# First layer of a four-layer graph network on one Trainium2 core: one block for the items' lists and the first normalisation, and a pick in steps of eight tiles

## The chip, the cores and the metric

The kernel runs on one core of one Trainium2 chip. The metric is the device time of one execution in microseconds (us); the median of three runs of the kernel before is 1856.59 us (1855.64 to 1858.67). The core has five engines that run side by side and wait for each other through semaphores: PE (TensorE, matmuls), DVE (VectorE), ACT (ScalarE), POOL (GpSimd) and SP (SyncE, which here only issues DMAs). Sixteen DMA engines move data between HBM and the on-chip memory.

## The reference

Four graph layers follow each other on 3125 nodes with 256 features and 53125 edges, each behind a layer norm and added to its input. The change touches only what comes before and inside layer 0, a GAT convolution with two outputs:

```python
h = jnp.maximum(_layernorm(x, axis=-1), 0.0)
...
z = feat @ W                      # 256 -> 2
el = z @ attn_l
er = z @ attn_r
e = jax.nn.leaky_relu(el[edge_src] + er[edge_dst], NEG_SLOPE)
m = jax.ops.segment_max(e, edge_dst, num_segments=N)
ex = jnp.exp(e - m[edge_dst])
denom = jax.ops.segment_sum(ex, edge_dst, num_segments=N)
alpha = ex / denom[edge_dst]
out = jax.ops.segment_sum(alpha[:, None] * z[edge_src], edge_dst, num_segments=N)
```

Edges are sorted by destination. Layers 1 to 3 (a GCN, a small attention, a GATv2) use the same edge lists and come later.

## The kernel before

Nodes lie in 25 tiles of 128. The sorted edges are cut into 440 *items*: an item is a tile of 128 edges whose destinations lie in one node tile. The program is a row of blocks (`nc.Block()`); within a block each engine has its own list of instructions, and all engines meet at the block's end, SP included, which waits there for its DMAs. The order on each engine is the order in which the code issues, so nothing else schedules.

**Block 1 (L249 to L378), the items' lists.** SP loads `tile_starts` and the node features `x` (six DMAs, L252 to L262). DVE counts, PE sums (L367), DVE finds the node tile of every item (`tile_of`, L322) and the group of edges (`group_i`, L324). SP stores `tile_of` (L267), waits until that has landed and reads it back to all partitions (L269). POOL gathers the destinations and sources of each item by eight indirect DMAs (L292, L293). When they have landed, DVE works the lists out (L331 to L350: `loc`, `on`, `starts`, `lasts`, `keeps`, least values), PE turns five lists of 440 items to columns (L372, L376), and DVE copies them from PSUM (L355 to L362). SP stores the rows of destinations and sources as bf16 (`dst_rows_d`, `src_rows_d`, L276).

**Block 2 (L631 to L708), the first normalisation.** SP loads the layer's weights (`wbuf`, L634), `attn` (L635) and `gate` (L636), which count up `l0_loads`. POOL prepares masks from `lasts`, `starts` and `loc` (L654 to L670), DVE scans them (L686, L687, eight scans), SP stores them (L641, L645) and loads `a5` (L647). Only then DVE runs `norm_tiles` over the 25 node tiles: statistics (L439, L446), reciprocal and shift (L450, L454), a copy of the turned tile from PSUM (L503), and the product `z` (L692). ACT takes the root (L468) and writes `h` (L476); PE waits for all of `l0_loads`, then turns each tile (L489) and multiplies (L497). DVE ends with `node_parts`, z split into three bf16 parts (L698 to L708).

**Block 3 (L752 to L886), the pick.** For each item the z of its source nodes and the logit of its destination nodes are picked by matmuls with 0/1 matrices. After a short part that spreads the logits over items (L811 to L848), a loop of 110 steps of `CHUNK` = 4 items runs. Each step t:
- SP: two DMAs (L802) read 512 bf16 from `src_rows_d` and `dst_rows_d`, each row broadcast to 128 partitions, into one of four slots of `edge_rows`. They wait until `places` of step t-4 has freed the slot.
- DVE `places` (L855): compares the slot with the partition's number and writes 0/1 into one of two slots of `place_ring`. It waits for the step's DMAs.
- PE `pick` (L827, L829): sixteen matmuls into bank t%2 and bank 2+t%2. It waits for `places`.
- POOL `distance` (L784, L789) and ACT `mask` (L760): a mask of the item's source tile, up to `MASKS` = 8 steps ahead. ACT also keeps the second product (L765).
- DVE `pick` (L865): product of the bank and the mask; DVE `add` (L871): its sum over 25 tiles.

DVE's order within a step is `places(t)`, `pick(t-1)`, `add(t-2)`. The blocks behind (segment maxima, sums, layers 1 to 3) are not touched.

Of the kernel before, what the change touches and what calls it, by code (L numbers as in the profile page):

```python
# [15 lines left out]
BF16 = mybir.dt.bfloat16  # L16
# [59 lines left out]
def build(nc, io, out):  # L76
# [51 lines left out]
    with ctx:  # L128
# [72 lines left out]
        loads = sem("loads", kept=True)  # L201
# [32 lines left out]
        lists = flat(h[:])[0:IPB, 2048:6400]  # L234
# [13 lines left out]

        with nc.Block() as block:  # L249
            @block.sync  # L250
            def _(sp):
                sp.dma_start(starts_i, io["tile_starts"].broadcast_to([NODE_TILES, EDGE_TILES])).then_inc(dst_loaded, 16)  # L252
                for t in range(5):
                    n = NODE_TILES // 5
                    if t < 4:
                        sp.dma_start(x[:, t * n:(t + 1) * n, :],
                                     io["x"][t * n * P:(t + 1) * n * P, :].rearrange("(t p) f -> p t f", p=P)
                                     ).then_inc(loads, 16)
                sp.dma_start(x[:, 20:24, :],
                             io["x"][20 * P:24 * P, :].rearrange("(t p) f -> p t f", p=P)).then_inc(loads, 16)  # L260
                sp.wait_ge(conv_done, 1)
                sp.dma_start(x[0:LAST_ROWS, NODE_TILES - 1, :], io["x"][(NODE_TILES - 1) * P:NODES, :]  # L262
                             ).then_inc(loads, 16)

                sp.wait_ge(tile_ready, 1)
                with nc.allow_non_contiguous_dma(reason="440 numbers, once"):
                    sp.dma_start(item_tile_d.rearrange("(b p) -> p b", b=BLOCKS), tile_of[:]).then_inc(tile_stored, 16)  # L267
                sp.wait_ge(tile_stored, 16)
                sp.dma_start(tile_col[:], item_tile_d.unsqueeze(0).broadcast_to([P, ITEMS])).then_inc(tile_back, 16)  # L269
                sp.wait_ge(group_ready, 1)  # L270
                with nc.allow_non_contiguous_dma(reason="440 numbers, once"):
                    sp.dma_start(edge_tile_d.rearrange("(b p) -> p b", b=BLOCKS), group_i[:]).then_inc(edge_tile_stored, 16)
                sp.wait_ge(edge_tile_stored, 16)
                sp.wait_ge(rows_ready, 2)
                for d, s in ((dst_rows_d, loc_b), (src_rows_d, lo_b)):
                    sp.dma_start(d.rearrange("(b p e) -> p b e", b=BLOCKS, e=P), s).then_inc(rows_stored, 16)  # L276
                sp.wait_ge(rows_stored, 32)
                sp.wait_ge(loads, 16 * 6)

            @block.gpsimd  # L280
            def _(pool):
                pool.iota(iota_i[:], [[1, P]], base=0, channel_multiplier=0).then_inc(consts_i, 1)
                pool.iota(pidx_i[:], [[0, 1]], base=0, channel_multiplier=1).then_inc(consts_i, 1)
                pool.iota(items_i[:], [[IPB, BLOCKS]], base=0, channel_multiplier=1).then_inc(consts_i, 1)
                pool.memset(ident[:], 0.0).then_inc(pool_chain_s, 1)
                pool.wait_ge(pool_chain_s, 1)
                pool.affine_select(out=ident[:], in_=ident[:], compare_op=ALU.not_equal, fill=1.0, base=0,
                                   pattern=[[-1, P]], channel_multiplier=1).then_inc(consts_i, 1)
                pool.wait_ge(group_ready, 1)
                for b in range(BLOCKS):  # L290
                    rows = bass.IndirectOffsetOnAxis(ap=group_i[:, b:b + 1], axis=0)
                    pool.indirect_dma_start(dst_ext_i[:, b, :], None, io["dst_ext"], rows).then_inc(lists_in[b], 16)  # L292
                    pool.indirect_dma_start(src_i[:, b, :], None, io["src_tiles"], rows).then_inc(lists_in[b], 16)  # L293

            @block.vector
            def _(dve):
                c = Chain(dve, "stage1_dve")
                c.mark(dve.memset(ones[:], 1.0))
                c.mark(dve.memset(eps_col[:], LN_EPS))
                dve.memset(x[:, NODE_TILES - 1, :], 0.0).then_inc(conv_done, 1)  # L300
                dve.wait_ge(consts_i, 4)
                c.mark(dve.tensor_copy(iota_b[:], iota_i[:]))
                c.mark(dve.tensor_copy(iota_t[:], iota_i[:, 0:NODE_TILES]))
                c.mark(dve.tensor_copy(p_index[:], pidx_i[:]))
                c.mark(dve.tensor_copy(items_f[:], items_i[:]))
                dve.wait_ge(dst_loaded, 16)
                c.mark(dve.tensor_copy(tile_starts, starts_i))
                dve.wait_ge(c.sem, c.n)
                c.link(dve.tensor_scalar(threshold, p_index[0:NODE_TILES, :], float(P), float(P), ALU.mult, ALU.add))

                c.link(dve.tensor_scalar(counted, tile_starts, threshold, 0.0, ALU.is_lt, ALU.add, accum_out=tile_count))
                c.link(dve.tensor_scalar(spread_counts, ident[0:NODE_TILES, 0:NODE_TILES], tile_count, None, ALU.mult))
                dve.sem_inc(counts_ready, 1)
                dve.wait_ge(sums_ready, 1)

                last = NODE_TILES - 1
                c.link(dve.tensor_scalar(below[:, 0:last], bank[0][:, 0:last], -1.0, 0.0, ALU.add, ALU.max))
                c.link(dve.tensor_tensor(below[:, 0:last], below[:, 0:last], iota_t[:, 0:last], ALU.add))

                c.link(dve.tensor_tensor(passed[:, :, 0:last], items_f[:].unsqueeze(2).broadcast_to([IPB, BLOCKS, last]),  # L320
                                         below[0:IPB, 0:last].unsqueeze(1).broadcast_to([IPB, BLOCKS, last]), ALU.is_gt))
                c.link(dve.tensor_reduce(tile_of[:], passed[:, :, 0:last], X_AXIS, ALU.add))  # L322
                dve.sem_inc(tile_ready, 1)
                c.link(dve.tensor_tensor(group_i[:], items_f[:], tile_of[:], ALU.subtract))  # L324
                dve.sem_inc(group_ready, 1)
                c.mark(dve.tensor_tensor(tile_onehot[:], tile_of[:].unsqueeze(2).broadcast_to([IPB, BLOCKS, NODE_TILES]),
                                         iota_t[0:IPB, :].unsqueeze(1).broadcast_to([IPB, BLOCKS, NODE_TILES]), ALU.is_equal))
                c.link(dve.tensor_scalar(base_of[:], tile_of[:], float(P), None, ALU.mult))
                for b in range(BLOCKS):
                    dve.wait_ge(lists_in[b], 32)  # L330
                c.link(dve.tensor_copy(dst_ext, dst_ext_i))  # L331
                cur = dst_ext[:, :, 1:P + 1]
                c.mark(dve.tensor_copy(src_f, src_i))
                c.mark(dve.tensor_scalar(lo_i, src_i, P - 1, None, ALU.bitwise_and))
                c.mark(dve.tensor_scalar(hi_i, src_i, 7, None, ALU.arith_shift_right))
                c.link(dve.tensor_tensor(loc, cur, base_of[:].unsqueeze(2).broadcast_to([IPB, BLOCKS, P]), ALU.subtract))
                dve.tensor_copy(lo_b, lo_i).then_inc(rows_ready, 1)
                c.mark(dve.tensor_copy(hi_f, hi_i))
                c.link(dve.tensor_scalar(tmp, loc, 0.0, None, ALU.is_ge))
                c.link(dve.scalar_tensor_tensor(out=on, in0=loc, scalar=float(P), in1=tmp, op0=ALU.is_lt, op1=ALU.mult))  # L340
                c.link(dve.scalar_tensor_tensor(out=loc, in0=loc, scalar=1.0, in1=on, op0=ALU.add, op1=ALU.mult))
                c.link(dve.tensor_scalar(loc, loc, -1.0, None, ALU.add))
                dve.tensor_copy(loc_b, loc).then_inc(rows_ready, 1)
                c.link(dve.tensor_tensor(tmp, cur, dst_ext[:, :, 0:P], ALU.not_equal))
                c.link(dve.scalar_tensor_tensor(out=starts[:], in0=tmp, scalar=-BIG, in1=on, op0=ALU.mult, op1=ALU.mult))
                c.link(dve.tensor_tensor(tmp, cur, dst_ext[:, :, 2:P + 2], ALU.not_equal))
                c.link(dve.tensor_tensor(lasts[:], tmp, on, ALU.mult))
# [17 lines left out]
            def _(pe):  # L365
# [8 lines left out]
                for n in range(2):  # L374
                    for b in range(BLOCKS):
                        ins = pe.transpose(bank[6 + n][0:1, b * IPB:(b + 1) * IPB], item_least[:, n, b:b + 1],  # L376
                                           ident[0:IPB, 0:IPB])
                ins.then_inc(cols_used, 1)  # L378

        class Norm:
# [2185 lines left out]
```

## Time and profile before

| | |
|---|---|
| median of three runs | 1856.59 us (1855.64 to 1858.67) |
| the profiled execution | 1859.16 us |
| its span, first to last instruction | 1857.3 us |
| block 1, lists | 0 to 41.46 us |
| block 2, masks and normalisation | 41.46 to 85.60 us |
| block 3, logits, then pick | 85.60 to 93.10, 93.10 to 246.85 us |
| everything behind | 246.85 to 1857.3 us |
| granted TensorE clock, mean over the span | 0.811 |

How to read it: the profile holds one execution. The span begins with the first instruction and ends with the last; the device time has 1.86 us more around it. Blocks follow each other, so microseconds that a block loses are lost to the whole, as far as the next block starts when the last engine of this one is done. The granted clock is a share of 2.4 GHz, so 0.50 is 1.2 GHz.

### The profile page before, as it was taken

Reading aid. Unit: us, or ns where it says so; the run is one execution under the profiler, and the core shown is the slowest. Engines: PE = TensorE matmul, PEld = TensorE weight load, DVE = VectorE, ACT = ScalarE, POOL = GpSimd, SP = SyncE. Lnnn points to the kernel's source line nnn. Section 1 sums busy time; section 2 is a strip of 40 time slices with the busy share of each in tenths; the row PEclk is TensorE's granted clock in tenths of the full one; section 3 lists DMA queues with packets and bytes.
Section 4 is the critical chain, followed back from the end, with each engine's and each line's share of the span. In section 5 each row is a group of like instructions: output and inputs, shape, how many; then the busy total and the mean of one; then the engine's idle time right before and its main releaser. Section 6 shows DMA issues by size and latency. Waiting matters only on the chain. (4 is left out here: it accounts for less than half of the span.)

```text
span 1857.3 us, 37577 instructions
## 1 busy us (share of the span) xinstructions
PE 1420.1 (76%) x8216; PEld 957.1 (52%) x8216; DVE 1381.2 (74%) x3601; ACT 775.4 (42%) x2476; POOL 1020.3 (55%) x1159
## 2 busy tenths in 40 slices
PE   1755528657787777786773789999999999999887
PEld 1655527534343333333342446676777777767642
DVE  4877777756555555555593876799999999999967
ACT  0433318441111111111152763465655565655555
POOL 3255500037777777777603707577777777777400
PEclk9555555788867787777786899999999999999995
DMA  4267610147777777777624426476766776677522
GB/s 90 54 177 190 187 50 8 40 145 231 219 216 223 227 225 221 217 218 230 198 91 86 115 88 177 131 194 190 198 191 190 194 194 190 193 194 194 148 77 87
DMA packets 324716, 301.31 MB, mean 162 GB/s; under 512 B 169198, under 2 KB 263721, under 8 KB 324544
## 3 DMA queue, kind: packets, MB, share of 16 engines
q1 hardware_dynamic: 265264, 165.22, 31.8%
q0 software_dynamic: 43472, 117.09, 23.2%
q10 hardware_dynamic: 15808, 17.04, 2.8%
q8 instruction: 66, 1.08, 0.2%
q14 instruction: 106, 0.87, 0.2%
HBM read 223.98 MB, written 75.14 MB: 161 GB/s over the span
## 5 line engine op out<-in xcount | busy, mean ns | idle before, releaser
L1958 POOL DMA_INDIRECT arena<-l_table,src_idx x440 | 466.4, 1060 | 214.8 <-issue 98.6
L1218 POOL DMA_INDIRECT arena<-gcn_table,arena x416 | 397.6, 956 | 288.5 <-POOLq L1076 157.9
L1330 PE MATMUL banks<-arena,onehot 128*128 x880 | 363.5, 545 | 150.6 <-DMA arena<-in_edge_attr 61.4
L1380 DVE TENSOR_TENSOR acc<-acc,banks 128x272 f32 x440 | 192.6, 438 | 211.8 <-PE banks L1330 204.2
L1330 PEld LDWEIGHTS banks<-arena,onehot 128*128 128x128 f32 x880 | 194.0, 249 | 291.9 <-issue 264.0
L2130 ACT ACTIVATE x<-banks 128x512 f32<-128x512 f32 (+1 forms) x233 | 138.2, 593 | 275.0 <-PE banks L2037 131.7
L1280 ACT ACTIVATE place_ring<-banks,ones 128x512 bf16<-128x512 f32 x110 | 75.6, 687 | 420.7 <-PE banks L1312 417.2
L2031 PE MATMUL banks<-xr_parts,place_ring 128*128 x1320 | 218.7, 276 | 16.5 <-DMA place_ring<-places_d 8.3
L2176 ACT ACTIVATE x<-arena,wbuf 128x64 f32<-128x64 f32 x880 | 222.3, 341 | 2.3 <-PE banks L2100 1.5
L2331 DVE TENSOR_TENSOR acc<-acc,banks 128x264 f32 x440 | 184.9, 420 | 25.0 <-DVE acc L2331 14.2
L2037 PE MATMUL banks<-arena,ident 128*128 128x260 f32 x660 | 199.8, 385 | 0.0
L2031 PEld LDWEIGHTS banks<-xr_parts,place_ring 128*128 128x128 bf16 x1320 | 125.6, 98 | 79.2 <-issue 25.2
L2206 DVE TENSOR_TENSOR x<-x,tile_col 128x1040 f32<-128x1040 f32 (+2 forms) x123 | 144.7, 1176 | 20.7 <-ACT x L2131 20.7
L1342 DVE TENSOR_SCALAR onehot<-iota_b,place_cols 128x128 f32<-128x128 bf16 x440 | 135.9, 310 | 21.6 <-issue 9.2
L2100 PE MATMUL banks<-x,onehot 128*128 128x264 f32 x448 | 125.9, 402 | 19.2 <-issue 9.7
L827 PE MATMUL banks<-node_parts,place_ring 128*128 128x50 bf16 x1320 | 89.5, 213 | 66.1 <-DVE place_ring L855 51.3
L2226 DVE TENSOR_REDUCE wbuf<-x 128x16 f32<-128x1040 f32 x110 | 135.1, 1228 | 0.0
L2100 PE MATMUL banks<-x 128*128 128x264 f32 x432 | 118.5, 394 | 14.2 <-issue 10.0
L2034 PE MATMUL banks<-we_parts,place_ring 128*128 128x260 bf16 x440 | 120.4, 274 | 0.2 <-DMA place_ring<-attr_parts_d 0.2
L827 PEld LDWEIGHTS banks<-node_parts,place_ring 128*128 128x128 bf16 x1320 | 73.4, 113 | 74.7 <-issue 69.1
L2100 PEld LDWEIGHTS banks<-x,onehot 128*128 128x128 f32 x448 | 81.0, 192 | 45.0 <-issue 33.6
L2037 PEld LDWEIGHTS banks<-arena,ident 128*128 128x128 f32 x660 | 99.8, 190 | 5.3 <-DMA arena<-l_table,src_idx 0.2
(397 smaller groups left out, 2347.8 us busy)
## 6 DMA issues: line engine op xcount, KB each, us to landing
onehots_d<-onehot SPq DMA_DIRECT2D x110, 256.0 KB, 2.7
onehot<-onehots_d SPq DMA_DIRECT2D x56, 256.0 KB
acc<-src_rows_d SPq DMA_DIRECT2D x110, 128.0 KB, 3.7
acc<-dst_rows_d SPq DMA_DIRECT2D x110, 128.0 KB, 4.3
places_d<-place_ring SPq DMA_DIRECT2D x110, 128.0 KB
place_ring<-places_d SPq DMA_DIRECT2D x110, 128.0 KB
place_ring<-attr_parts_d SPq DMA_DIRECT2D x440, 32.0 KB
x<-onehots_d SPq DMA_DIRECT2D x54, 256.0 KB
```

What stands on the lines that cost most here:

```text
L827: pe.matmul(bank[slot][:, u * VALS:(u + 1) * VALS], place_ring[:, slot, 0, e], node_parts[:, part, :], start=(part == 0), stop=(part == 2))
L1218: pool.indirect_dma_start(edge_ring[:, e % ROWS_KEPT, 0:FEAT], None, gcn_table, bass.IndirectOffsetOnAxis(ap=edge_src[:, e:e + 1], axis=0) ...
L1330: pe.matmul(bank[u % ACC_BANKS][:, 0:GCN_COLS], onehot[:, u, :], edge_ring[:, bass.ds(slots_at[t % G], 1), :].rearrange("p a f -> p (a f)" ...
L1380: dve.tensor_tensor(into, into, bank[t % ACC_BANKS][:, 0:GCN_COLS], ALU.add).then_inc(added1, 1)
L1958: pool.indirect_dma_start(slots[:, t % SLOTS, :], None, l3_table, bass.IndirectOffsetOnAxis(ap=src_idx[:, t:t + 1], axis=0)).then_inc(rows ...
L2031: pe.matmul(into, places, xr_parts[:, bass.ds(tiles[t // G][t % G], 1), k, :].rearrange("p a f -> p (a f)"), start=(k == 0), stop=False)
L2037: ins = pe.matmul(into, ident[:], slots[:, t % SLOTS, :], start=False, stop=True)
L2100: pe.matmul(bank[5 + t % 3][:, 0:OUT_COLS], onehots_of(q)[:, t % 4, :], weighted[:, t % 8, :], start=True, stop=True).then_inc(collected3, 1)
L2130: act.activation(into[:, :, :, 0:HEAD_DIM], sums[:, :, 0:FEAT].rearrange("p i (h d) -> p i h d", h=HEADS), ACT.Relu)
L2176: act.activation(weighted[:, t % 8, d], slots[:, t % SLOTS, d], ACT.Identity, scale=shares3[:, g % 2, 4 * k + j, hd:hd + 1])
L2206: return dve.tensor_tensor(rows, rows, att_cols.unsqueeze(1).broadcast_to([P, n, L3_COLS]), ALU.mult)
L2331: dve.tensor_tensor(into, into, bank[5 + t % 3][:, 0:OUT_COLS], ALU.add).then_inc(added3, 1)
```

## The change

Blocks 1 and 2 become one. SP issues the layer's loads among those of `x`: `wbuf` behind the first four, `attn` and `gate` behind the last. On DVE, `norm_tiles` and `node_parts` stand directly behind `base_of`, with a wait for each fifth of `x` (`landed`); the work on the lists, the copies and the scans follow behind them. On PE, the turning of lists stands behind all 25 tiles. On POOL, the part of the mask work that doesn't need the lists comes right behind the gathers. The lists move from `h` to `acc`, since `h` is now written meanwhile. The pick runs in 55 steps of `PICK` = 8 items instead of 110 of 4, still with four slots of rows and two of places; the places lie in the room of `sums_rhs` (an unused part of `arena` at that time), and masks run 4 steps ahead instead of 8.

```diff
-        loads = sem("loads", kept=True)
+        x_in = [sem(f"x_in{t}") for t in range(5)]
...
-        lists = flat(h[:])[0:IPB, 2048:6400]
+        lists = flat(acc[:])[0:IPB, 0:2112]
...
+                if landed:
+                    landed(t)
                 dve.bn_stats(stat[:, slot, :],
...
                 sp.dma_start(wbuf[:, :, 0:2], io["l0_w"]).then_inc(l0_loads, 16)
+                sp.dma_start(x[:, 20:24, :],
+                             io["x"][20 * P:24 * P, :].rearrange("(t p) f -> p t f", p=P)).then_inc(x_in[4], 16)
+                sp.wait_ge(conv_done, 1)
+                sp.dma_start(x[0:LAST_ROWS, NODE_TILES - 1, :], io["x"][(NODE_TILES - 1) * P:NODES, :]
+                             ).then_inc(x_in[4], 16)
                 sp.dma_start(attn[:], io["l0_attn"].broadcast_to([P, 6])).then_inc(l0_loads, 16)
                 sp.dma_start(gate[:], io["gate"]).then_inc(l0_loads, 16)
...
+                pool.wait_ge(cols_ready, 1)
+                pool.tensor_scalar(mask_rows[:, :, 1, :], lasts[:], -BIG, None, ALU.mult)
+                pool.tensor_copy(mask_rows[:, :, 0, :], starts[:]).then_inc(resets_ready, 1)
...
+                def landed(t):
+                    if t % 5 == 0:
+                        dve.wait_ge(x_in[t // 5], 16 if t < 20 else 32)
...
-                norm_tiles(dve, s0, [], plain_cols(dve), keep_z)
+                norm_tiles(dve, s0, [], plain_cols(dve), keep_z, landed)
...
+                for b in range(BLOCKS):
+                    dve.wait_ge(lists_in[b], 32)
+                c.link(dve.tensor_copy(dst_ext, dst_ext_i))
...
+                dve.wait_ge(resets_ready, 1)
+                for b in range(BLOCKS):
+                    c.mark(dve.tensor_tensor_scan(mask_rows[:, b, 2, :], mask_rows[:, b, 0, :], never, 0.0, ALU.add, ALU.max))
...
+                pe.wait_ge(l0_loads, 48)
+                project(pe, s0, [(0, 0, 2)], keep=h)
+                pe.wait_ge(cols_ready, 1)
+                pe.wait_ge(s0.out_free, 2 + NODE_TILES)
...
+        PICK = 8
+        PICK_EDGES = PICK * P
+        PICKS = ITEMS // PICK
+        MASKS = 4
         ROW_SLOTS = 4
-        edge_rows = flat(acc[:])[:, 3072:3072 + ROW_SLOTS * CHUNK_EDGES].bitcast(BF16).rearrange(
+        edge_rows = flat(acc[:])[:, 2704:2704 + ROW_SLOTS * PICK_EDGES].bitcast(BF16).rearrange(
             "p (s k e) -> p s k e", s=ROW_SLOTS, k=2)
+        pick_places = flat(sums_rhs)[:, 0:2 * PICK_EDGES].bitcast(BF16).rearrange("p (s k e) -> p s k e", s=2, k=2)
...
-                                     d[bass.ds(t * CHUNK_EDGES, CHUNK_EDGES)].unsqueeze(0).broadcast_to([P, CHUNK_EDGES])
+                                     d[bass.ds(t * PICK_EDGES, PICK_EDGES)].unsqueeze(0).broadcast_to([P, PICK_EDGES])
...
-                tile_loop(dve, EDGE_CHUNKS - 4, MASKS, three, first=4)
+                tile_loop(dve, PICKS - 4, MASKS, three, first=4)
```

SP's list at the program's start, before (`wbuf`, `attn` and `gate` come only in block 2):

```order
L252 DMA xr_parts<-in_tile_starts 25x416
L256 DMA x<-in_x 128x5x256 x4
L259 DMA x<-in_x 128x4x256
L262 DMA x<-in_x 53x256
L267 DMA item_tile_d<-tile_of 110x4x1
L269 DMA tile_col<-item_tile_d 128x440
```

The same place now (line numbers are those of the changed kernel; `in_l_w` is the layer's weights):

```order
L502 DMA xr_parts<-in_tile_starts 25x416
L506 DMA x<-in_x 128x5x256 x4
L509 DMA wbuf<-in_l_w 128x2x2
L510 DMA x<-in_x 128x4x256
L513 DMA x<-in_x 53x256
L515 DMA attn<-in_l_attn 128x6
L516 DMA gate<-in_gate 128x25
L520 DMA item_tile_d<-tile_of 110x4x1
```

The two small loads take the place that the store of `item_tile_d` had, behind the last DMA of `x`.

DVE behind `base_of` now (before, L331, the first cast of the lists, stood here; `BN_STATS` is the first instruction of the normalisation, L371 the copy of a turned tile):

```order
L613 TENSOR_SCALAR base_of<-tile_of 110x4
L307 BN_STATS stat<-x 128x6
L314 BN_AGGR moments<-stat 128x2
L307 BN_STATS stat<-x 128x6
L314 BN_AGGR moments<-stat 128x2
...
L307 BN_STATS stat<-x 128x6
L318 RECIPROCAL rstd<-small 128x1
L371 COPY arena<-banks 128x256
L322 SCALAR_TENSOR_TENSOR shift<-moments,rstd 128x1
```

Statistics of five tiles stand ahead of the first copy (L371), which needs PE and so `l0_loads`.

DVE at the end of the merged block, from the last part of z on:

```order
L637 CAST node_parts<-node_rest 128x50
L640 CAST acc<-acc 110x520
L642 CAST xr_parts<-acc 110x512
...
L659 TENSOR_REDUCE item_least<-keeps 110x4
L664 COPY place_cols<-banks 128x440 x2
...
L671 CAST item_tile<-tile_col 1x440
L674 SCALAR_TENSOR_TENSOR arena<-arena 110x128
L675 SCALAR_TENSOR_TENSOR arena<-arena 110x128
```

The lists (from L640), the copies (from L664) and the scans (L674, L675), which stood ahead of the normalisation, now stand behind it, and the scans are the last work of the block.

## Rows read from the trace of the kernel before

**Rows 1.** Windows: us, busy of PE, PEld, DVE, ACT, POOL, clock, DMA share, GB/s.

```profile
85.60:93.10 7.50, 2.94 (x7) 1.15 (x7) 4.06 (x7) 3.02 (x8) 6.71 (x19) 0.50 0.66 138
93.10:246.85 153.75, 89.95 (x1760) 80.07 (x1760) 116.58 (x330) 57.05 (x212) 79.01 (x202) 0.50 0.70 181
4.00:12.00 8.00, 0.61 (x2) 0.49 (x2) 1.49 (x8) 0.00 (x0) 4.24 (x5) 1.00 1.10 355
```

**Rows 2.** Groups by line, 93.10 to 246.85: count, busy us, mean ns, idle before, releasers.

```profile
L855 DVE TENSOR_SCALAR place_ring<-acc,p_index 128x1024 bf16<-128x1024 bf16 x110 | 55.4, 504 | 33.1 <-DMA acc<-dst_rows_d 31.9 <-issue 0.4 <-PE banks L829 0.3
...
L784 POOL TENSOR_TENSOR arena<-hi_col,iota_t 128x100 f32<-128x100 f32 x101 | 41.0, 406 | 54.4 <-ACT arena L760 53.6 <-issue 0.7
L865 DVE TENSOR_TENSOR acc<-banks,arena 128x200 f32<-128x200 f32 x110 | 39.6, 360 | 3.8 <-PE banks L829 2.7
L760 ACT ACTIVATE arena<-arena,ones 128x100 f32<-128x100 f32 x102 | 38.5, 378 | 49.9 <-DVE acc L865 48.2 <-POOL arena L784 1.7
L789 POOL TENSOR_TENSOR arena<-arena 128x100 f32<-128x100 f32 x101 | 38.1, 378 | 7.9
L871 DVE TENSOR_REDUCE arena<-acc 128x200 f32 x104 | 36.5, 351 | 0.1
L765 ACT COPY xr_parts<-banks 128x12 f32 x96 | 16.2, 169 | 35.8 <-PE banks L829 35.8
```

**Rows 3.** Timeline of DVE within the pick: start, us, instruction.

```profile
163.75 0.49 DVE L855 TENSOR_SCALAR place_ring<-acc,p_index 128x1024 bf16<-128x1024 bf16 x1 [0.21 <-DMA acc<-dst_rows_d]
164.15 0.36 DVE L865 TENSOR_TENSOR acc<-banks,arena 128x200 f32<-128x200 f32 x1
164.43 0.35 DVE L871 TENSOR_REDUCE arena<-acc 128x200 f32 x1
```

**Rows 4.** DMA issues in the pick: count, KB each, median us to landing.

```profile
acc<-src_rows_d SPq DMA_DIRECT2D x106, 128.0 KB, 3.6
acc<-dst_rows_d SPq DMA_DIRECT2D x106, 128.0 KB, 4.3
```

**Rows 5.** DMA issues, 41.4 to 46, a small load on idle queues.

```profile
gate<-in_gate SPq DMA_DIRECT2D x1, 12.5 KB, 2.2
```

**Rows 6.** Timeline of SP's issues in blocks 1 and 2.

```profile
7.21 2.47 SPq L267 DMA_DIRECT2D item_tile_d<-tile_of  x1
22.22 0.35 SPq L269 DMA_DIRECT2D tile_col<-item_tile_d  x1
...
53.35 2.80 SPq L645 DMA_DIRECT2D masks_d<-arena  x4
56.19 0.82 SPq L647 DMA_DIRECT2D a<-node_terms_d  x1
```

**Rows 7.** Timeline of all engines, blocks 1 and 2.

```profile
23.82 0.43 DVE L331 CAST h<-h 110x520 f32<-110x520 int32 x1 [17.18 <-DMA h<-in_src_tiles,group_i]
...
33.37 0.68 DVE L350 TENSOR_REDUCE item_least<-keeps 110x4 f32<-110x512 f32 x1
...
40.59 0.37 DVE L362 CAST item_tile<-tile_col 1x440 int32<-1x440 f32 x1
...
45.41 0.39 DVE L686 TENSOR_TENSOR_SCAN arena<-arena 110x128 f32<-110x128 f32 x1
...
46.05 1.45 DVE L686 TENSOR_TENSOR_SCAN arena<-arena 110x128 f32<-110x128 f32 x1
...
52.72 1.38 PE L489 MATMUL banks<-ident,h 128*128 128x128 f32 x4 [13.63 <-ACT h L476]
...
84.92 0.19 DVE L708 CAST node_parts<-node_rest 128x50 bf16<-128x50 f32 x1
85.60 0.36 SPq L802 DMA_DIRECT2D acc<-src_rows_d  x1
```

**Rows 8.** Waits of SP's queue: us in total, times, longest.

```profile
SPq L650 <- DMA a<-node_terms_d: 2.4, 1, 2.4
```

More of the change, by code:

```diff
@@ L427, in from_products, with norm_tiles @@
             return products
-        def norm_tiles(dve, s, updates, copy_cols, finish, later=()):
+        def norm_tiles(dve, s, updates, copy_cols, finish, landed=None, later=()):
             n = len(updates)
@@ L668, in _ @@
                 pool.memset(node_terms[:, 3:5, :], 1.0)
[L669 to L679 removed]
+                pool.wait_ge(mask_steps, 3)
@@ new lines, in _ @@
+                for b in range(BLOCKS):
+                    c.mark(dve.tensor_tensor_scan(mask_rows[:, b, 2, :], mask_rows[:, b, 0, :], never, 0.0, ALU.add, ALU.max))
+                    c.mark(dve.tensor_tensor_scan(mask_rows[:, b, 3, ::-1], mask_rows[:, b, 1, ::-1], never, 0.0, ALU.add, ALU.max))
+                dve.wait_ge(c.sem, c.n)
+                dve.sem_inc(masks_ready, 1)
+            @block.scalar
+            def _(act):
+                norm_rows(act, s0, keep=h)
+            @block.tensor
@@ new lines, in _ @@
+            def _(pe):
+                pe.wait_ge(counts_ready, 1)
+                pe.matmul(bank[0][:, 0:NODE_TILES], ones[0:NODE_TILES, :], spread_counts, start=True, stop=True
+                          ).then_inc(sums_ready, 1)
+                pe.wait_ge(l0_loads, 48)
+                project(pe, s0, [(0, 0, 2)], keep=h)
+                pe.wait_ge(cols_ready, 1)
+                pe.wait_ge(s0.out_free, 2 + NODE_TILES)
+                for n, rows in enumerate((loc, on, lasts[:], src_f, hi_f)):
+                    for b in range(BLOCKS):
+                        ins = pe.transpose(bank[1 + n][:, b * IPB:(b + 1) * IPB], rows[:, b, :], ident[0:IPB, 0:IPB])
+                    ins.then_inc(cols_used, 1)
+                for n in range(2):
+                    for b in range(BLOCKS):
+                        ins = pe.transpose(bank[6 + n][0:1, b * IPB:(b + 1) * IPB], item_least[:, n, b:b + 1],
+                                           ident[0:IPB, 0:IPB])
+                ins.then_inc(cols_used, 1)
@@ L773, in mask_and_keep @@
                     mask(t, slot)
-                tile_loop(act, EDGE_CHUNKS - MASKS, MASKS, mask_and_keep, first=MASKS)
-                for t in range(EDGE_CHUNKS - MASKS, EDGE_CHUNKS):
+                tile_loop(act, PICKS - MASKS, MASKS, mask_and_keep, first=MASKS)
+                for t in range(PICKS - MASKS, PICKS):
                     keep_second(t, t % 2)
@@ L793, in _ @@
                 distance(1, 1)
[L794 removed]
+                tile_loop(pool, PICKS - 2, MASKS, lambda t, u, rnd: distance(t, u % 2), first=2)
             @block.sync
@@ L806, in _ @@
                     load(t, t, 0)
-                tile_loop(sp, EDGE_CHUNKS - ROW_SLOTS, ROW_SLOTS, load, first=ROW_SLOTS)
+                tile_loop(sp, PICKS - ROW_SLOTS, ROW_SLOTS, load, first=ROW_SLOTS)
             @block.tensor
@@ L833, in _ @@
                 pick(1, 1, 0)
-                tile_loop(pe, EDGE_CHUNKS - 2, 2, pick, first=2)
+                tile_loop(pe, PICKS - 2, 2, pick, first=2)
             @block.vector
```

279 lines of the change are left out of this document (116 added, 163 removed).

## The prediction

> **What bounds the kernel now.** I read first the page's slices, to see that the change lies in the first 247 of 1857 us; then the windows by stage; then the groups by line and the DMA issues inside the pick; last the timeline at the seams of the two first blocks. The chain that ended last says nothing here: it covers only the end of the span.
>
> The pick takes 153.75 us for 110 steps [rows 1], 1.40 us a step. No engine fills that: per step DVE is busy 1.06 us, PE 0.82, POOL 0.72, ACT 0.52. The reader should look at what `places` waits for: 31.9 us of DVE's idle time ended with the landing of the step's rows, and nothing else comes near it; the product (L865) waits for PE 2.7 us in all [rows 2]. POOL's and ACT's long waits are of engines that ran ahead as far as their slots go. So the pick hangs on its loads. Their engines are 0.70 busy at 181 GB/s, while the loads of `x` ran at 355 GB/s [rows 1]: not full, but near enough that both their latency and their rate count. With four slots a load goes round in 4 x 1.40 = 5.59 us: 0.50 for `places` [rows 2], 4.3 from the second issue to landing [rows 4], and 0.79 for SP's waking, the first issue and the turn on DVE.
>
> Blocks 1 and 2 are chains. In block 1 DVE sits idle 17.18 us until the gathers have landed [rows 7]; in block 2 normalisation follows the masks and runs from 52.72, PE's first turn, to 85.11 [rows 7].
>
> **Part 1: eight items a step.** Bytes stay the same; DMAs, waits, semaphores and DVE instructions halve. A step now loads 2 x 256 KB = 524288 bytes. I cost it in two ways.
>
> By the loop: of the 4.3 us to landing, 2.2 is what a 12.5 KB load needs on idle queues [rows 5]; the other 2.1 is transfer and queueing of bytes, which doubles. `places` grows from 0.50 to at most 1.0; I take 0.8. Loop: 0.8 + 0.8 + 2.2 + 4.2 = 8.0 us for four steps, 2.0 a step.
>
> By the rate: 181 GB/s at share 0.70 would be 259 at 1.00 [rows 1], and 524288 / 259000 = 2.02 us.
>
> The other engines must stay under that. DVE's three instructions start 0.40 and 0.28 apart; with 0.28 for the third the free pace of today is 0.96 [rows 3]. Doubled at most 1.92; if each instruction kept a fixed part of 0.19, what a cast of 50 columns takes whole [rows 7], 1.35. I take 1.75, near the upper end, because PE needs 2 x 0.82 = 1.64 at the same clock of 0.50 [rows 1] between a place and its product. POOL needs at most 2 x (0.406 + 0.378) = 1.57, ACT 2 x (0.378 + 0.169) = 1.09 [rows 2]; both are covered by the loads, and if loads were free DVE would still be above them. Masks four steps ahead cover as many items as eight did.
>
> Loads at 2.0 and DVE at 1.75 lie close, and neither is regular, so I take **2.1 us a step**: 55 x 2.1 = 115.5 us, 38.2 less than 153.75. Ends: 1.75 (96.3 us, 57.5 less) and 2.80, twice today's (nothing). The 7.50 us ahead of the loop stay; the first loads land meanwhile, as now.
>
> **Part 2: one block.** What decides is when PE may begin: it waits for all of `l0_loads`. The store that stood where `attn` and `gate` now stand was issued at 7.21, and SP's wait for its landing ended at 22.22 [rows 6]: the queues are full of `x` and of gathers until then. I take 22.2 for `l0_loads`. So DVE does statistics of five tiles early and then stands still, as it did before. From PE's first turn at 52.72 to the end of `node_parts` took 32.4 us [rows 7]: **54.7**. Then, moved behind it, the lists, 23.82 to 34.05, 10.2 us: 64.9. PE's turning and the copies to 40.96, 6.9 us [rows 7]: 71.8. Eight scans: they took 0.39 alone and up to 1.45 beside POOL's mask work [rows 7]; POOL now starts that work at 64.9 and has the 6.9 us of copies for it, so I take 8 x 0.39 = 3.1: 74.9. Now the masks' stores are last: SP issues them, then `a5`, and waits, 53.35 to 59.41 before [rows 6, 8], 6.1 us that normalisation hid and nothing hides any more: 81.0. The step into the next block costs 0.5, as from 85.11 to 85.60 [rows 7]: **81.5 instead of 85.6, a gain of 4.1 us**. A barrier and the wait for the gathers go; the stores' landing comes in.
>
> Ends: x has 3.2 MB, which at 355 GB/s [rows 1] from 4 us on is in by 13; if `attn` and `gate` land right behind it, the gain is 13. If four scans take 1.45, it is zero. The value 22.2 comes from the nearest row, a DMA in the same place of the same queue. The Trainium skill (DMA: Bandwidth & Descriptors, Queues, rings and completion order) says that completion is not in the order of issue on one queue, a later DMA can be done first; by that the two loads could be in at 13 and the total 9 us lower, but the row shows a DMA of that place landing at 22.
>
> Sum: 38.2 + 4.1 = 42.3 us. The profiled execution took 1859.16 us, so 1816.9; the median lies 2.6 below that execution: **1814 us**.
>
> **Rivals.**
>
> *DVE sets the pace.* If longer rows let the DMA engines run at the 355 GB/s that they showed for `x` [rows 1], a step loads in 1.48 us and DVE's 1.75 decides: 96.3 us, a gain of 57.5 + 4.1, **1795 us**. For it: that row, and a share of only 0.70. Against: `x` comes from ever new addresses, while here 128 partitions read the same row. The same page of the Trainium skill (Specifications) gives 358 GB/s as a core's HBM limit, an estimate of 1.46 us a step and again 1795; the row on `x` agrees, the row on the pick, at half of it, doesn't.
>
> *The broadcast has its own rate.* If 181 GB/s is what such a load can do, and the share of 0.70 hides engines that wait for one address, nothing of part 1 remains but the halved latencies: 2.8 us a step, only the 4.1 us, **1852 us**. For it: `places` waits 31.9 us for rows although four steps are under way [rows 2]. Against: 0.70 is not full.
>
> *Slower: twice the row is slower per byte.* The first eight loads of the pick, issued together, moved at 138 GB/s on average [rows 1], the wait for the first landing included. Should 256 KB broadcasts, all hitting one row at once, run at that rate in the loop, a step takes 3.80 us at L802, 209 us in all, 55 more; with the 4.1 gained **1908 us**. It decides from 2.88 us a step, 182 GB/s, upwards: from there part 2 no longer pays for it. Against: the steady window is better than the start, so it is the start's latency that makes this number.
>
> *The merge hides nothing.* If `l0_loads` come after 26 us, part 2 costs instead of saving; alone it moves the total by a few us around 1818, within the forecast's own range.
>
> **How the numbers follow.** Forecast (1.9 to 2.4 us a step, 1803 to 1831): 0.55. DVE's pace: 0.17. The broadcast's own rate, with what lies between it and the forecast: 0.20. Slower: 0.05. Something not seen, of either sign: 0.03. The range 1797 to 1847 takes the forecast, the upper part of the second case and most of the third; about 0.2 stays outside. What a measurement can tell from no change is about 0.2%, 3.7 us; the third case at its end (1852) is still a gain of 0.25%. Faster by more than that 0.91, within it 0.04, slower 0.05.
>
> **What would show it.** Right, if the loop of 55 steps takes some 115 us, `places` still waits for its rows but less in all than 31.9 us, the DMA share is near 0.9 and GB/s near 250; if DVE's first copy from PSUM comes at 23 us and the next block starts at 81 to 82. DVE's pace shows as no DMA wait ahead of `places` and a place every 1.75 us. The broadcast's own rate shows as a GB/s near 181 with longer waits ahead of each place. Wrong in part 2, if PE's first turn is far from 22.3, or the scans keep their 1.45 us. The forecast as a whole is wrong if the step is above 2.4 or under 1.9 us.

## The result and the profile after

The change takes 1800.16 us (median of 4 runs, 1799.29 to 1802.58) against 1857.13 (1855.64 to 1858.67) of the kernel before on the same chip: ratio 0.9698, 95% interval 0.9684 to 0.9713. The forecast was 1814; in the range of 1797 to 1847 the result lies near the lower end. The profiled execution took 1799.29 us, its span is 1797.5.

The windows by stage, in the columns of [rows 1]: the stretch from the first load of rows to the first `places` of the change, and the pick.

```profile
78.91:86.76 7.85, 2.94 (x7) 1.15 (x7) 4.39 (x8) 1.85 (x4) 6.16 (x12) 0.50 0.74 252
86.76:184.86 98.10, 78.51 (x1760) 73.80 (x1760) 92.68 (x165) 33.38 (x107) 58.29 (x98) 0.50 0.88 275
```

The pick's block starts at 78.91 us, 6.69 earlier than before, and the pick itself takes 98.10 us in place of 153.75 [rows 1], 55.65 less; the stretch between grew by 0.35. So the next block starts 61.99 us earlier (184.86, before 246.85). The spans differ by 59.8: some 2 us are lost on the way to the end, and in the medians 57.0 remain. Executions of one kernel differ by as much (a kernel below has 1841.95 to 1849.98 in seven), so these last microseconds were not followed.

Where the pick's time went, the groups by line of the change from 86.8 to 184.8 us (columns as in [rows 2]):

```profile
L851 DVE TENSOR_SCALAR arena<-acc,p_index 128x2048 bf16<-128x2048 bf16 x55 | 41.4, 754 | 0.7 <-DMA acc<-dst_rows_d 0.4 <-DVE acc L844 0.2
...
L861 DVE TENSOR_TENSOR acc<-banks,arena 128x400 f32<-128x400 f32 x55 | 31.5, 572 | 4.6 <-PE banks L825 2.4
L867 DVE TENSOR_REDUCE arena<-acc 128x400 f32 x48 | 26.8, 559 | 0.0
```

L851 is what L855 was in [rows 2]. Its 31.9 us of waiting for rows are 0.4 now. DVE's three instructions work on twice the items and grew to 754, 572 and 559 ns, 1.50, 1.59 and 1.59 times what they took: 1.89 us for a step of eight against 2.43 for two of four. They start one behind the other, with no wait for rows (timeline of DVE, as in [rows 3], and among it the end of one step's matmuls from the timeline of PE):

```profile
114.27 0.74 DVE L851 TENSOR_SCALAR arena<-acc,p_index 128x2048 bf16<-128x2048 bf16 x1
114.93 0.57 DVE L861 TENSOR_TENSOR acc<-banks,arena 128x400 f32<-128x400 f32 x1
115.42 0.56 DVE L867 TENSOR_REDUCE arena<-acc 128x400 f32 x1
115.89 0.74 DVE L851 TENSOR_SCALAR arena<-acc,p_index 128x2048 bf16<-128x2048 bf16 x1
116.53 0.18 PE L825 MATMUL banks<-acc,arena 128*128 x1
116.75 0.58 DVE L861 TENSOR_TENSOR acc<-banks,arena 128x400 f32<-128x400 f32 x1
117.24 0.56 DVE L867 TENSOR_REDUCE arena<-acc 128x400 f32 x1
117.72 0.74 DVE L851 TENSOR_SCALAR arena<-acc,p_index 128x2048 bf16<-128x2048 bf16 x1
```

From place to place the first step takes 1.62 us and the second 1.83: there the product (L861) starts 0.86 us behind its place and not 0.66, as soon as PE's matmuls end at 116.71. Most of the loop goes on in such pairs.

The loads, 100 to 180 us (the second of a step's two, as in [rows 4]: twice the KB, not twice the time to landing):

```profile
acc<-dst_rows_d SPq DMA_DIRECT2D x44, 256.0 KB, 5.2
```

The merged block, timeline of all engines, most lines left out:

```profile
9.97 0.43 SPq L516 DMA_DIRECT2D gate<-in_gate  x1
20.69 1.12 PE L357 MATMUL banks<-ident,h 128*128 128x128 f32 x4 [15.76 <-DMA gate<-in_gate]
...
53.14 0.43 DVE L640 CAST acc<-acc 110x520 f32<-110x520 int32 x1
62.69 0.68 DVE L659 TENSOR_REDUCE item_least<-keeps 110x4 f32<-110x512 f32 x1
69.93 0.37 DVE L671 CAST item_tile<-tile_col 1x440 int32<-1x440 f32 x1
70.34 0.42 DVE L674 TENSOR_TENSOR_SCAN arena<-arena 110x128 f32<-110x128 f32 x1
72.57 0.40 DVE L675 TENSOR_TENSOR_SCAN arena<-arena 110x128 f32<-110x128 f32 x1
73.06 2.08 SPq L537 DMA_DIRECT2D masks_d<-arena  x4
78.91 0.35 SPq L798 DMA_DIRECT2D acc<-src_rows_d  x1
```

The last two of the small loads (DMA issues, 0 to 25 us):

```profile
attn<-in_l_attn SPq DMA_DIRECT2D x1, 3.0 KB, 6.4
gate<-in_gate SPq DMA_DIRECT2D x1, 12.5 KB, 10.7
```

PE stands still 15.76 us, until `gate` has landed, 10.7 us after its issue; `attn`, issued at 7.43, was in by the profile at about 13.9. From PE's start at 20.69 to 78.91 it is one chain: normalisation, the lists, the copies, the scans, the stores and their landing.

### The profile page after: what moved, and what is told of

The parts are those of the page before. It is cut to its first block and busy times, and to the rows that moved or that the text cites. A ratio compares the mean times of both kernels' runs of the same rounds, so it can differ in the third digit from the quotient of the medians.

```text
span 1797.5 us, 35998 instructions
## 1 busy us (share of the span) xinstructions
PE 1412.2 (79%) x8216; PEld 950.9 (53%) x8216; DVE 1353.7 (75%) x3436; ACT 749.9 (42%) x2366; POOL 996.7 (55%) x1049
## 3 DMA queue, kind: packets, MB, share of 16 engines
q1 hardware_dynamic: 249424, 165.21, 31.9%
## 5 line engine op out<-in xcount | busy, mean ns | idle before, releaser
L2096 PEld LDWEIGHTS banks<-x 128*128 128x128 f32 x432 | 77.1, 190 | 36.8 <-issue 26.2
L823 PE MATMUL banks<-node_parts,arena 128*128 128x50 bf16 x1320 | 78.2, 214 | 21.6 <-ACT xr_parts L761 11.5
```

The source lines that it names most:

```text
L2096: pe.matmul(bank[5 + t % 3][:, 0:OUT_COLS], onehots_of(q)[:, t % 4, :], weighted[:, t % 8, :], start=True, stop=True).then_inc(collected3, 1)
```

## The experiments

Twelve kernels ran. In the table "ratio" is to the kernel before on the same chip, and "pace" the mean distance between two starts of `places`, from the seventh to the fourth last, in us per step of so many items.

| kernel | what differs | us | ratio (95%) | pace |
|---|---|---|---|---|
| before | | 1857.1 | | 1.382 (4) |
| the change | | 1800.16 | 0.9698 (0.9684 to 0.9713) | 1.750 (8) |
| e1_merge_only | one block, pick as before | 1848.23 | 0.9957 (0.9941 to 0.9973) | 1.371 (4) |
| e2_pick_only | two blocks, eight items | 1801.26 | 0.9718 (0.9699 to 0.9737) | 1.745 (8) |
| e3_two_slots | change, 2 slots of rows | 1858.32 | 1.0029 (1.0016 to 1.0041) | 2.892 (8) |
| e4_eight_small_slots | e1, 8 slots of rows | 1824.14 | 0.9833 (0.9813 to 0.9854) | 1.164 (4) |
| e5_light_steps | change, work cut | 1797.35 | 0.9694 (0.9675 to 0.9714) | 1.710 (8) |
| e6_weights_first | change, weights earlier | 1785.58 | 0.9638 (0.9606 to 0.9670) | 1.755 (8) |
| e7_ten_items | change, ten items | 1792.06 | 0.9665 (0.9646 to 0.9685) | 2.046 (10) |
| e8_ten_and_first | both of these | 1780.27 | 0.9591 (0.9572 to 0.9610) | 2.047 (10) |
| e9_light_half_loads | e5, half the loads | 1796.14 | 0.9666 (0.9639 to 0.9693) | 1.699 (8) |
| e10_half_loads | change, half the loads | 1794.46 | 0.9663 (0.9626 to 0.9699) | 1.727 (8) |
| e11_light_pe_loop | e9, PE's loop over 4 steps | 1790.77 (1 run) | | 1.642 (8) |
| e12_pe_loop | change, PE's loop over 4 steps | 1796.87 | 0.9688 (0.9670 to 0.9706) | 1.741 (8) |

### Do the two parts add?

The diff of the change, cut in two: e1_merge_only has everything up to the merged block and leaves the pick, e2_pick_only has `PICK` and what hangs on it and leaves the blocks.

> The merged block alone; the pick stays in steps of four items with four slots of 1 KB rows. Theory (the two parts add): the next block starts at about 78.9 us as in the trace of the change (85.6 before), the pick stays at 1.40 us per step (153.8 us), so about 1850.4 us, 6.7 under the 1857.1 before. Rival (the pick's waits swallow an earlier start, or the whole 59.8 us needs both parts): 1855 to 1857.

> The pick in steps of eight alone; the two blocks stay apart. Theory (the two parts add): next block at 85.6 us, pick about 98 us at 1.74 to 1.78 us per step, so about 1802 us (55 under the before); the 2 us that the change loses again in the last layers, if they belong to the pick, show here as 1804. Rival (the merged block is what lets the pick's loads run faster): pick over 110 us, 1814 or more.

In the first the pick's block starts at 78.55 us and the pace is 1.371; the ratio is worth 8 us. `places` waits for rows as in [rows 2] (its line, over the whole span):

```profile
L846 DVE TENSOR_SCALAR place_ring<-acc,p_index x110: 468/486/681, 86.1 to 235.7; 128x1024 bf16<-128x1024 bf16 x110
its engine sat idle before it (us, times) until:
  DMA acc<-dst_rows_d: 28.2, 48
```

In the second the pick runs at 1.745, with 0.4 us of waiting for rows, from 93.16 to 191.15 us. 0.43% and 2.82% make 3.25%, against 3.02% measured for both: they add within the intervals, and about nine tenths of the gain are the pick's.

### What held the loads?

Two theories were left after the result. A: the loads before were bound by how much is asked for at a time. B: rows of 2 KB move faster than rows of 1 KB. The change doubles both; two kernels double one each.

```diff
-        ROW_SLOTS = 4
+        ROW_SLOTS = 2
```

> The change with two slots of eight items' rows in place of four: 1 MB of rows asked for at a time, as before the change, in rows of 2 KB as in the change. Theory A (the old pick was bound by how much was asked for at a time, over the time that one load takes to land): at least 2.5 us per step (1.74 us of transfer, some 2.2 us fixed, 0.74 us of the place, over two slots) and up to 2.8 us (1 MB in the 5.6 us that four old steps took), pick 138 to 154 us, time 1840 to 1856. Theory B (2 KB rows move faster than 1 KB rows, whatever is asked for): 1.75 to 1.9 us per step, 1800 to 1808.

```diff
-        ROW_SLOTS = 4
+        ROW_SLOTS = 8
-        edge_rows = flat(acc[:])[:, 3072:3072 + ROW_SLOTS * CHUNK_EDGES].bitcast(BF16).rearrange(
+        edge_rows = flat(acc[:])[:, 2704:2704 + ROW_SLOTS * CHUNK_EDGES].bitcast(BF16).rearrange(
```

> The merged block with steps of four items and eight slots in place of four: 2 MB asked for at a time, as in the change, in rows of 1 KB as before it. To be compared with the merged block alone. Theory A (amount asked for): loads no longer waited for, DVE's own 1.10 us per step, pick about 121 us, time about 1817. Theory B (1 KB rows move at 187 GB/s whatever is asked for): 1.40 us per step, about 1850, as the merged block alone.

With two slots of 2 KB rows the pace is 2.892, the whole gain is lost, and `places` waits for rows 62.5 us (its line, and the window 100 to 150 us):

```profile
L851 DVE TENSOR_SCALAR arena<-acc,p_index x55: 743/753/1079, 86.6 to 243.2; 128x2048 bf16<-128x2048 bf16 x55
its engine sat idle before it (us, times) until:
  DMA acc<-dst_rows_d: 62.5, 43
```

```profile
100.00:150.00 50.00, 25.19 (x568) 23.63 (x565) 29.36 (x52) 11.33 (x36) 20.29 (x36) 1.00 0.61 178
```

The kernel before, with the same 1 MB asked for in rows of half the length, in the same window:

```profile
100.00:150.00 50.00, 29.51 (x580) 26.21 (x578) 38.50 (x109) 19.70 (x72) 28.79 (x72) 0.50 0.74 192
```

178 GB/s against 192. A slot goes round in 2 x 2.89 = 5.8 us, in the kernel before in 4 x 1.38 = 5.5: with twice the bytes in a load it takes 0.3 us more, and most of that is the longer place (504 ns before, 753 now). That is a little beyond theory A's own 2.8 us and 1856. With eight slots of 1 KB rows the loads move at 233 GB/s and `places` no longer waits for them (groups by line 86 to 210 us, window 100 to 150):

```profile
L846 DVE TENSOR_SCALAR place_ring<-acc,p_index 128x1024 bf16<-128x1024 bf16 x108 | 52.2, 484 | 3.3 <-issue 2.7 <-PE banks L820 0.3
...
L856 DVE TENSOR_TENSOR acc<-banks,arena 128x200 f32<-128x200 f32 x106 | 38.6, 364 | 13.9 <-PE banks L820 13.7
```

```profile
100.00:150.00 50.00, 35.26 (x688) 31.36 (x688) 42.89 (x131) 23.34 (x85) 33.76 (x87) 0.50 0.82 233
```

A holds, B falls: with at most 1 MB asked for the pick moves 178 to 192 GB/s, and the longer rows are not the faster ones. The pace of e4 is 1.164 and not the 1.10 expected, because DVE's product now waits 13.7 us for PE (2.7 in [rows 2]); so its 1824 us are 7 above what was expected. These two also divide the pick's gain. From the first place to the next block it takes 152.3 us in e1, 128.9 in e4, 98.1 in the change. More bytes asked for are worth 23 us by themselves; longer steps another 31, with half as many instructions on DVE, POOL and ACT (PE has as many as before); and longer steps without more bytes nothing (160.7 us in e3).

### Have the loads room left in the change?

In the steady pick of the change the DMA engines show a share of 0.95 (window 100 to 150 us):

```profile
100.00:150.00 50.00, 40.66 (x914) 38.20 (x911) 47.74 (x86) 18.32 (x57) 33.37 (x57) 0.50 0.95 297
```

That left open whether the loads set the pace together with DVE. So the work was cut and the loads kept:

```diff
-                        for part in range(3):
+                        for part in range(1):
...
-                    dve.tensor_tensor(picked[:, slot, :, :, :], bank[slot][:, 0:PICK * VALS].rearrange("p (u v n) -> p u v n", u=PICK, v=2),
+                    dve.tensor_tensor(picked[:, slot, 0:1, :, :], bank[slot][:, 0:VALS].rearrange("p (u v n) -> p u v n", u=1, v=2),
...
```

> The change with the work of each step cut and its loads kept: PE forms one of the three parts, and DVE's pick and add cover one item of the eight (the others' values are zero), so the picked values are not those of the reference. DVE then needs about 1.0 us per step (0.74 for the places and two short instructions), PE 0.8, and POOL's two distances 1.2 us. Theory (DVE sets the pace in the change, the loads have room): 1.2 to 1.4 us per step, 375 to 437 GB/s of rows, pick 66 to 77 us, time 1766 to 1780. Rival (the loads themselves end at about 301 GB/s and DVE's pace only falls together with them): 1.74 us per step still, pick 96 us, 1798 to 1800.

The pace hardly moved, to 1.710: by its number the rival. But `places` waited for rows only 7.0 us in all, so the cause was still open. Two kernels took the bytes away:

```diff
-                    for k, d in enumerate((src_rows_d, dst_rows_d)):
+                    both = isinstance(t, int) and t < ROW_SLOTS
+                    for k, d in enumerate((src_rows_d, dst_rows_d) if both else (src_rows_d,)):
...
-                    dve.wait_ge(rows_in[row_slot], rnd * 32 + 32)
+                    dve.wait_ge(rows_in[row_slot], rnd * 16 + 32)
```

> The light steps again, but from the fifth step on only the sources' rows are loaded (the targets' rows of the first four steps are used again, so the picked values are not those of the reference): half the bytes, in the same 2 KB rows. Theory (the light steps stood at 1.71 us because the loads end there, 307 GB/s at 0.98 DMA share): 1.2 to 1.45 us per step, pick 66 to 80 us, time 1767 to 1783. Rival (the chain of PE, ACT's copies and POOL's masks held the light steps at 1.71 us): 1.65 to 1.71 us per step still, 1793 to 1797.

> The change with its full work and half the loads, in the same way (the picked values are not those of the reference). Theory (DVE sets the pace of the change): 1.70 to 1.75 us per step, time 1796 to 1800. Rival (the loads set it as much): nearer to DVE's busy time without its waits, 1.60 to 1.65 us per step, pick 5 to 8 us shorter, 1792 to 1795.

The windows 100 to 150 us of the light steps, of the light steps with half the loads, and of the full steps with half the loads:

```profile
100.00:150.00 50.00, 39.98 (x468) 32.80 (x468) 33.35 (x87) 18.44 (x59) 38.92 (x59) 0.50 0.98 306
```

```profile
100.00:150.00 50.00, 40.26 (x474) 33.12 (x473) 33.60 (x88) 18.63 (x59) 38.72 (x59) 0.50 0.51 153
```

```profile
100.00:150.00 50.00, 41.10 (x925) 38.61 (x923) 48.19 (x88) 18.56 (x58) 33.84 (x58) 0.50 0.51 152
```

Half the bytes, 0.51 instead of 0.98 of the DMA engines, and the light steps keep their 1.70 us; the full steps go from 1.750 to 1.727. So the loads bind neither, 0.02 us a step at most is theirs: what the light steps stood at was the engines' own chain, and in the full steps DVE is busy 48.19 of 50 us. (The median of the full steps, 1794.46 us, is what the rival gave, but its four executions run from 1788.62 to 1800.27, so the pace decides.) The light steps turned out light for DVE alone. PE is busy 39.98 us with 468 matmuls and 41.10 with 925, so the 16 matmuls of a light step take it 1.37 us and the 32 of a full one 1.42; why half of them take nearly as long is open. The 306 GB/s of the light steps were no ceiling either: ten items moved at 318, below. Where the loads end was not found.

### PE's stops

In both the change and the light steps PE stands still for about half a microsecond before every second step, which the trace puts down to ACT's copy. PE's loop turns every two steps.

```diff
-                tile_loop(pe, PICKS - 2, 2, pick, first=2)
+                tile_loop(pe, PICKS - 2, 4, lambda t, u, rnd: pick(t, u % 2, rnd), first=2)
```

> The light steps with half the loads, and PE's loop written out over four steps in place of two. In the light steps PE stands still 0.51 to 0.56 us before every second step, however the trace names the releaser, and 0.15 us before the others. Theory (that stop is the turn of PE's loop, and PE with it holds the light steps at 1.70 us): it comes before every fourth step, and the pace falls by half of 0.38/2, to about 1.60 us per step. Rival (PE really waits there for ACT's copy, as the trace names it): the stop stays before every second step, 1.70 us.

> The change with PE's loop written out over four steps in place of two, nothing else. In the change PE stands still 0.46 us before every second step and nearly nowhere else, 3.43 us for two steps, while DVE is busy 0.95 of the time. Theory (PE with the turn of its loop holds the change at 1.74 us, DVE follows): the pace falls by up to 0.115 us, to DVE's own 1.65 to 1.68 us per step, 3 to 5 us less, about 1795 to 1797. Rival (DVE sets the pace by itself): 1.74 us still, 1799 to 1801.

The starts of PE behind a stop: first the change, then the light steps, then the change with the longer loop.

```profile
115.26 0.28 PE L823 MATMUL banks<-node_parts,arena 128*128 128x50 bf16 x3 [0.46 <-ACT xr_parts L761]
118.73 0.28 PE L823 MATMUL banks<-node_parts,arena 128*128 128x50 bf16 x3 [0.47 <-ACT xr_parts L761]
```

```profile
112.15 0.20 PE L824 MATMUL banks<-node_parts,arena 128*128 128x50 bf16 x1 [0.56 <-ACT xr_parts L761]
113.67 0.20 PE L824 MATMUL banks<-node_parts,arena 128*128 128x50 bf16 x1 [0.16 <-issue]
115.34 0.20 PE L824 MATMUL banks<-node_parts,arena 128*128 128x50 bf16 x1 [0.32 <-ACT xr_parts L761]
118.72 0.20 PE L824 MATMUL banks<-node_parts,arena 128*128 128x50 bf16 x1 [0.52 <-ACT xr_parts L761]
```

```profile
112.33 0.28 PE L823 MATMUL banks<-node_parts,arena 128*128 128x50 bf16 x3 [0.51 <-ACT xr_parts L761]
115.66 0.28 PE L823 MATMUL banks<-node_parts,arena 128*128 128x50 bf16 x3 [0.37 <-ACT xr_parts L761]
117.28 0.28 PE L823 MATMUL banks<-node_parts,arena 128*128 128x50 bf16 x3 [0.20 <-DVE arena L851]
119.17 0.28 PE L823 MATMUL banks<-node_parts,arena 128*128 128x50 bf16 x3 [0.47 <-ACT xr_parts L761]
```

In the light steps (the second fence is of those with the longer loop) the long stop of 0.52 to 0.56 comes once in four steps, the one between shrinks to 0.32, and the pace falls to 1.642, a bit over half of what was expected. With 1.37 us of matmuls and a stop of some 0.53 or 0.15 by turns, a light step took PE 1.71 us, so PE with its stops held the light steps. The turn of PE's loop makes some 0.2 us of the long stop, 0.05 a step when every second turn goes, which is the fall of 0.057; what the remaining 0.32 waits for is open. In the change the same edit brings 0.01 us a step: with the turn gone, PE waits for DVE's place instead (the stop of 0.20). So neither engine alone makes the 1.75 us: DVE's three take 1.62 where nothing holds them, PE's matmuls 1.43 (78.51 us for 55 steps) and its stops 0.3. A product waits for PE, the next place comes later by that, and PE's next matmuls wait for this place. How much of the 1.75 hangs on which of the two was not separated. The ratio, 0.9688, is that of the change within the intervals.

### What the merged block waits for, and a better version

```diff
                                      ).then_inc(x_in[t], 16)
+                    if t == 0:
+                        sp.dma_start(wbuf[:, :, 0:2], io["l0_w"]).then_inc(l0_w_in, 16)
-                sp.dma_start(wbuf[:, :, 0:2], io["l0_w"]).then_inc(l0_loads, 16)
...
-                pe.wait_ge(l0_loads, 48)
+                pe.wait_ge(l0_w_in, 16)
```

> The change with the first layer's small weights issued behind the first tile of x, not behind the fourth, and PE waiting for them alone; attn and gate are waited for by DVE where it uses them. Theory (the first normalisation of the merged block stands still from 9.5 to 20.7 us only for the small loads, which land behind all of x): PE's first turn at about 10 us in place of 20.7, everything behind it up to 10.7 us earlier, so about 1790; with the last tiles of x landing later than they are needed, half of that, 1795. Rival (the lists' gathers or the last x tiles end last in that block anyway): 1799 to 1800.

PE's first turn and the first load of the next block:

```profile
9.94 1.38 PE L357 MATMUL banks<-ident,h 128*128 128x128 f32 x4 [4.91 <-ACT h L344]
...
68.64 0.35 SPq L800 DMA_DIRECT2D acc<-src_rows_d  x1
```

PE starts 10.75 us earlier, the next block 10.27: the block's whole chain hung on `gate`. Its time is 4 us below what was expected; the ratio to before is lower than that of the change by 0.0060, 11 us.

```diff
-        PICK = 8
+        PICK = 10
-        edge_rows = flat(acc[:])[:, 2704:2704 + ROW_SLOTS * PICK_EDGES].bitcast(BF16).rearrange(
+        edge_rows = flat(acc[:])[:, 1680:1680 + ROW_SLOTS * PICK_EDGES].bitcast(BF16).rearrange(
```

(`picked` and `er_parts` move down to make room.)

> The change with ten items in a step (44 steps, rows of 2.5 KB) and the same four slots. By the slopes between the four-item and eight-item rows DVE would need 0.88 + 0.68 + 0.66 us of busy time, with the overlap seen in the change about 2.07 us per step; PE's 40 pairs 2.05 us. Theory (DVE's fixed share of an instruction is what is saved): pick 91 to 92 us in place of 95.7, time about 1795. Rival (the loads are at their end with 301 GB/s, and ten items want 317): 2.17 us per step, pick 95.6 us, 1799 to 1800.

> Both of the last two at once. Theory (they touch different stretches and add): about 1785 if both work as said. Rival: only the earlier weights count, about 1790.

The groups by line of the first, 90 to 172 us, and its window 95 to 155:

```profile
L851 DVE TENSOR_SCALAR arena<-acc,p_index 128x2560 bf16<-128x2560 bf16 x40 | 35.1, 877 | 0.0
L861 DVE TENSOR_TENSOR acc<-banks,arena 128x500 f32<-128x500 f32 x40 | 27.0, 675 | 2.8 <-PE banks L825 1.4
L867 DVE TENSOR_REDUCE arena<-acc 128x500 f32 x37 | 24.5, 663 | 0.0
```

```profile
95.00:155.00 60.00, 50.67 (x1173) 48.03 (x1170) 58.68 (x89) 20.39 (x59) 45.08 (x59) 0.53 0.99 318
```

DVE's three take 0.88, 0.68 and 0.66 us, as the slopes said, the pace is 2.046 where 2.07 was expected, DVE is busy 58.68 of 60 us, and the loads follow at 318 GB/s. It takes 1792.06 us. Its first place comes at 87.86 us, the next block at 180.27, 92.4 us for the pick against 98.1. Both edits together take 1780.27 us, 5 less than expected, ratio 0.9591 (0.9572 to 0.9610): the best version of this study, some 20 us under the change, of which the earlier weights bring about 11.

## Why the prediction was right or wrong

**The forecast as a whole** is in its range and, by its own sign, wrong: a step under 1.9 us was to refute it. No wait for rows and a place every 1.75 us, the signs it gave for the rival with DVE, are what the trace shows. The 1800 us are in the range because the range reaches down to 1797, close to that rival's 1795, and not because the forecast's account of the step held.

**The pick hangs on its loads** was right: in e4 nothing but the number of slots is changed against e1, the waits go and 23 us with them.

**2.1 us a step** was wrong, it is 1.750, and this is the term that was mis-sized: 55 steps were put at 115.5 us, the pick took 98.1. The step that failed is "the other 2.1 is transfer and queueing of bytes, which doubles". I took the whole rest of the landing time above a small load's 2.2 us as time that grows with bytes. Measured, the landing of the second load went from 4.3 to 5.2 us as its bytes doubled, 0.9 more and not 2.1, although the rows of up to four steps of the new size were asked for at a time; e3 makes a slot's whole round 0.3 us longer. With 5.2 us in place of 6.4, and the 0.8 and 0.8 of the prediction, the loop would have been 6.8 us, 1.70 a step, and DVE would have been named. The second estimate, by the rate, failed as well: 259 GB/s was to be the rate at a full share, and the pick moves 297 at 0.95. That the two agreed at 2.0 was no support, since both let time grow with the bytes.

**DVE 1.75 us a step** met the pace to the second decimal by luck. DVE's own distance is 1.62 us, and the reason for choosing 1.75 near the upper end, PE's 1.64, measures 1.43; the 1.75 comes from the product's wait for PE in every second step. The rival that DVE sets the pace, which had 0.17, gave 1795 us and came nearest: the engines decide and not the loads, but DVE and PE between them. Its condition was not needed: the rows need not run at 355 GB/s, 300 are enough for 1.75 us. The Trainium skill (DMA: Bandwidth & Descriptors, Specifications) gives 358 GB/s as a core's limit; no run here came nearer to it in the pick than 321 (e8, 95 to 155 us).

**PE 1.64, covered by DVE**: too much for the matmuls, 1.43, and not covered; its stops were not in the sum, and with the 0.46 us before every second step PE takes 3.47 us for two (115.26 to 118.73), 1.74 each, as much as the pace. **POOL and ACT** stayed covered: POOL is busy 58.29 of 98.10 us.

**The merge, 4.1 us**: 6.69 were measured, and the chain is the predicted one, with no link longer than I took it. PE's first turn comes at 20.69 and not 22.3 (1.6); the lists, 10.2 us, and the copies, 6.9, are as said; the eight scans take 2.6 us and not 3.1, at 0.40 to 0.42 us each, with POOL's mask work over before them, at 69.0; and stores and step take 5.9 us instead of 6.6. That `l0_loads` would not be in at 13 but with what stands around them in the queue was the decision, and it held for `gate` alone, which was in at 20.7. `attn`, issued at 7.43 and so nearest to the row that the 22.2 was taken from (7.21), was in at about 13.9. So the value came out right by the slower of the two; why `gate` took 10.7 us and `attn` 6.4 is open. The Trainium skill (DMA: Bandwidth & Descriptors, Queues, rings and completion order) allows a later DMA to be done first; no run here shows it of these two. What e6 shows is that PE need not have waited for these two at all.

**The broadcast's own rate** (0.20) and **slower** (0.05) fell: 181 GB/s was no limit of such loads, and rows of twice the length moved at 297.

**The sum**: 42.3 us were predicted up to the next block, 61.99 came: 17.5 more from the pick and 2.6 from the merge, less 0.35 ahead of the loop. Some 2 us went again later, so the profiled execution is 17.6 us under the predicted 1816.9, and the median 13.8 under 1814.

## What to carry to other kernels

Where an engine waits for loads while their DMA engines are not full, first count the bytes that are asked for at a time and divide by a slot's round: if twice the slots at the same size move more, it was that, and slots or larger loads both help. A load's time to landing was not a fixed part and a part that doubles with its bytes (4.3 us became 5.2), so bound it by a run with another size before costing a larger one. Once the loads are free, the engines set the pace, and two that hand each step to one another are to be costed together, with their stops: here DVE's 1.62 and PE's 1.43 us made 1.75. And a wait for several small loads belongs behind the one that is needed.

## What was not expected of the hardware

**The clock made no difference to the pick.** In the change TensorE's granted clock is 0.50 (1.2 GHz) through the pick, and it fell there at 70 to 80 us, with PE busy 1.05 of 10 us; with the weights earlier it stayed at 1.00 (2.4 GHz), though PE was as idle in the corresponding stretch (1.11 of 10 us). Why it fell in the one and not in the other is open.

```profile
70.00:80.00 10.00, 1.05 (x5) 0.66 (x5) 2.94 (x10) 0.00 (x0) 0.98 (x2) 0.56 0.54 148
```

```profile
60.00:70.00 10.00, 1.11 (x5) 0.66 (x5) 2.79 (x9) 0.16 (x1) 1.25 (x3) 1.00 0.52 143
```

The two picks, 100 to 150 us, are alike; the one of the change stands above, this is the one with the weights earlier:

```profile
100.00:150.00 50.00, 41.61 (x938) 39.10 (x936) 48.25 (x88) 18.47 (x59) 34.27 (x59) 1.00 0.99 303
```

The product of 50 columns took 214 ns in the one and 213 in the other, PE was busy 40.66 and 41.61 us of the 50 from 100 to 150, and the pace was 1.750 and 1.755.

**A DMA share near 1 was no sign of a bound.** The light steps showed 0.98 at 306 GB/s, and with the half of it taken away they kept their pace; ten items showed 0.99 at 318.
